# Spreading attention queries from two parts, and making rows of maxima from two TensorE products

### Which function is being tuned?

```python
def feature_map(x): return exp(-square(x) * 0.5)

def mix(x, Wq, bq, Wk, bk, Wv, bv, Wo, bo):        # heads of 8
    q, k, v = feature_map(x @ Wq + bq), feature_map(x @ Wk + bk), x @ Wv + bv
    return (sum(q * k, over each head) * v) @ Wo + bo

def attention(x, wq, wk, wv, wo, bo):
    q, k, v = x @ wq, x @ wk, x @ wv                # 16 heads of 8
    scores = where(key later than query, -inf, einsum('bqhd,bkhd->bhqk', q, k))
    return einsum('bhqk,bkhd->bqhd', softmax(scores / sqrt(8)), v) @ wo + bo

def moe_ff(x, gate_w, w1, w2, w3):
    best, idx = top_k(x @ gate_w, 2)
    weight = softmax(best) placed at idx, 0 elsewhere
    return sum over experts e of weight[e] * ((silu(x @ w1[e]) * (x @ w2[e])) @ w3[e])

x = x + mix(norm(x), ...)
y = norm(x)
a = y + attention(norm(y) * ln1_scale + ln1_shift, ...)
out = x + a + moe_ff(norm(a) * ln2_scale + ln2_shift, ...)
```

### What was edited?

The queries of a chunk were projected twice: once by a weight matrix with each column at every fourth row (`q_unit`, four products), to which the spread of the heads was added with signs, and once compactly (`k_unit`) to get the heads. Now there is only the compact projection, beside the keys in one tile; one ScalarE copy takes the heads of both, one DVE subtraction the rests of both, and `q_spread` places heads and rests by two tables of zeros and ones, eight fp32r products in place of four. The table that ScalarE copies to fp32r is twice as wide; the loaded parameters have nearly the same size as before.

For the rows of maxima, two fp32 transposes per context followed by a ScalarE copy (heads) and a DVE operation (rests) become two fp32 products with the identity and two fp32r products of the negated, rounded maxima, summed in PSUM, followed by one ScalarE copy.

The sum of the output so far with the residual moves from two DVE operations, between `z` and its statistics, to GpSimd (`out_begun`), and GpSimd makes three residual steps instead of four for each half. The estimates of the plan and its constants (`FILL_FIRST`, `CHUNK_FIRST`, `EASE`) change, and with them the order on the engines.

```diff
-FILL_FIRST, CHUNK_FIRST = 25.0, 3.0
-EASE = 0.3
+FILL_FIRST, CHUNK_FIRST = 12.0, 1.0
+EASE = 0.1
...
-    pool("ones", 0, 0.8)
+    pool("ones", 0, 1.1)
...
-        pe("q", c, 0.9, ("turned1", c), *if_(c, ("q_place", c - 1)), *if_(0 < c <= 2, ("q_place_v", c - 1)))
-        pe("q_spread", c, 0.4, ("q_heads", c), ("q", c))
-        pe("k", c, 0.68, ("turned1", c), *if_(c, ("k_rests", c - 1), ("q_heads", c - 1)))
-        pe("v", c, 0.45, ("turned1", c), ("k", c), ("q", c), ("v_out", c - 1) if c else ("values_out", NC - 1))
+        pe("k", c, 0.68, ("turned1", c), *if_(c, ("k_rests", c - 1)))
+        pe("v", c, 0.45, ("turned1", c), ("k", c), ("v_out", c - 1) if c else ("values_out", NC - 1))
+        pe("q_spread", c, 0.6, ("k_rests", c), ("signs", 0), *if_(c, ("q_place", c - 1)), *if_(0 < c <= 2, ("q_place_v", c - 1)))
         if c == 0:
-            act("signs", c, 0.5, ("values_out", 0))
-        act("q_heads", c, 0.22, ("k", c), *if_(c, ("q_spread", c - 1)))
-        act("q_place", c, 0.5 * PLACED_BY_ACT[c], ("q_spread", c), ("signs", 0), ("zero_queries", 0), ("zero_queries", 1))
+            act("signs", c, 0.95, ("values_out", 0))
+        act("q_place", c, 0.5 * PLACED_BY_ACT[c], ("q_spread", c), ("zero_queries", 0), ("zero_queries", 1))
         if PLACED_BY_ACT[c] < HG:
             dve("q_place_v", c, 0.6 * (HG - PLACED_BY_ACT[c]), ("q_spread", c), ("zero_queries", 0), ("zero_queries", 1))
-        act("k_heads", c, 0.3, ("k", c))
+        act("k_heads", c, 0.4, ("k", c))
         act("v_out", c, 0.27, ("v", c), )
-        dve("k_rests", c, 0.35, ("k_heads", c))
+        dve("k_rests", c, 0.47, ("k_heads", c))
...
-        pe("scores", n, 0.06 + w / 2300, ("q_place", t), ("q_place_v", min(t, 1)), ("k_rows", t),
+        pe("scores", n, 0.02 + w / 2400, ("q_place", t), ("q_place_v", min(t, 1)), ("k_rows", t),
...
-        pe("turn_max", c, 0.25, ("max_spread", c), *if_(c == 0, ("q_place", NC - 1)))
-        act("max_heads", c, 0.35, ("turn_max", c), *if_(c >= 2, ("max_rows", c - 2)))
-        dve("max_rows", c, 0.4, ("max_heads", c), *if_(c >= 2, ("max_placed", c - 2)))
+        pe("turn_max", c, 0.4, ("max_spread", c), *if_(c == 0, ("q_place", NC - 1)))
+        act("max_rows", c, 0.35, ("turn_max", c), *if_(c >= 2, ("max_placed", c - 2)))
...
-        pe("exponents", e, 0.05 + w / 2300 + (0.03 + n * BLOCK / 2000 if CAUSAL[m] else 0.0), ("max_placed", c),
+        pe("exponents", e, 0.02 + w / 2400 + (0.03 + n * BLOCK / 2400 if CAUSAL[m] else 0.0), ("max_placed", c),
...
-        dve("z", h, 0.66, ("project", h), ("residual_moved", h), ("residual_moved", 1))
+        dve("z", h, 0.36, ("project", h), ("residual_moved", h), ("residual_moved", 1))
+        pool("out_begun", h, 0.7, ("z", h))
...
-        dve("combine", m, 0.53, ("down", m), ("gating", 3 * h + 2), *if_(m == EXPERTS, ("z", 1)))
+        dve("combine", m, 0.53, ("down", m), ("gating", 3 * h + 2), *if_(e == 0, ("out_begun", h)))
...
-        wq_s, wk_s, wv_s, wo_s, fbo_r = (later[:, BLOCK + i * D:BLOCK + (i + n) * D]
-                                         for i, n in ((0, NG), (NG, 1), (NG + 1, 1), (NG + 2, 1), (NG + 3, 1)))
-        end = BLOCK + (NG + 4) * D
+        wq_s, wk_s, wv_s, wo_s, fbo_r = (later[:, BLOCK + i * D:BLOCK + (i + 1) * D] for i in range(5))
+        end = BLOCK + 5 * D
         gate_s = later[:, end:end + EXPERTS]
-        is_max_rest, max_sign = (later[:, end + EXPERTS + n:end + EXPERTS + n + 1] for n in range(2))
-        wqc_s = later[:, end + EXPERTS + 2:end + EXPERTS + 2 + D]
-        signs_f = later[:, end + EXPERTS + 2 + D:end + EXPERTS + 2 + D + NG * P]
+        rows_f = later[:, end + EXPERTS:end + EXPERTS + 2 * NG * P]
...
-        kparts = sb("kparts", [P, 3, SEQ])
-        signs_s = sb("signs_s", [P, NG * P])
+
+        parts = sb("parts", [P, 2, NC, W + WQ])
+        rows_s = sb("rows_s", [P, 2, NG * P])
         kop, qop = sb("kop", [P, NG, SEQ]), sb("qop", [P, NG, SHARE, OWN])
         vop = sb("vop", [P, NT, HEADS, HD + 1])
         probs = [sb(f"probs{i}", [P, HG * BANK]) for i in range(NB)]
-        qhead = sb("qhead", [P, WQ])[:, :]
+
+        key_ones = probs[0][:, 0:SEQ]
         rowmax = sb("rowmax", [P, NG, HG, TQ])
         first_max = sb("first_max", [P, NG, HG, TH])
 
         spread = [sb(f"spread{i}", [P, TH, MAX_ROWS + SHARE]) for i in range(2)]
-        maxheads, maxrows = ([sb(f"{n}{i}", [MAX_ROWS, HALF]) for i in range(2)] for n in ("maxheads", "maxrows"))
+
+        relief = [sb(f"relief{i}", [P, TH, MAX_ROWS + SHARE]) for i in range(2)]
+        maxrows = [sb(f"maxrows{i}", [MAX_ROWS, HALF]) for i in range(2)]
         unread = [sb(f"unread{i}", [P, BANK], BF16) for i in range(2)]
         recip = sb("recip", [P, TQ, HG])
-        y0, xy0 = (flat[0:BLOCK, (8 + 4 * n) * W:(12 + 4 * n) * W].rearrange("p (t d) -> p t d", t=NT) for n in range(2))
-        yo, xyo = sb("yo", [P, TQ, D]), sb("xyo", [P, TQ, D])
+        y0 = flat[0:BLOCK, 8 * W:12 * W].rearrange("p (t d) -> p t d", t=NT)
+        yo, xown = sb("yo", [P, TQ, D]), sb("xown", [P, TQ, D])
...
+                    g_.tensor_copy(identr[:, :].bitcast(F32R), ident[:, :])
...
-                        (xy0[:, at, :], mine, y0[:, at, :], ALU.add))[step]
+                        (y0[:, at, :], y0[:, at, :], wide(fbo_r[0:BLOCK, :].unsqueeze(1)), ALU.add))[step]
...
+                def out_begun(h):
+                    pool.wait_ge(sem("z"), h + 1)
+                    for moved in residual_in:
+                        pool.wait_ge(moved, 16 * 4)
+                    g_.tensor_tensor(xo[:, tiles_of(h), :], z[:, tiles_of(h), :], xown[:, tiles_of(h), :], ALU.add)\
+                        .then_inc(sem("out_begun"), 1)
...
-                    to = slice(c * W, (c + 1) * W)
                     dve.wait_ge(sem("k_heads"), c + 1)
-                    v.tensor_tensor(kparts[:, 1, to].bitcast(F32R), bK[:, 0:W], kparts[:, 0, to], ALU.subtract)\
+                    v.tensor_tensor(parts[:, 1, c, :].bitcast(F32R), bK[:, 0:W + WQ], parts[:, 0, c, :], ALU.subtract)\
                         .then_inc(sem("k_rests"), 1)
...
-                def max_rows(c):
-
-                    dve.wait_ge(sem("max_heads"), c + 1)
-                    if c >= 2:
-                        dve.wait_ge(maxrows_in[c - 2], 16)
-                    v.scalar_tensor_tensor(maxrows[c % 2][:, :].bitcast(F32R), misc[0:MAX_ROWS, 0:HALF],
-                                           is_max_rest[0:MAX_ROWS], maxheads[c % 2][:, :], ALU.mult, ALU.subtract)\
-                        .then_inc(sem("max_rows"), 1)
...
                     v.tensor_tensor(z[:, tiles_of(h), :], o, yo[:, tiles_of(h), :], ALU.add).then_inc(sem("z"), 1)
-                    v.tensor_tensor(xo[:, tiles_of(h), :], o, xyo[:, tiles_of(h), :], ALU.add).then_inc(sem("z"), 1)
...
-                    a.copy(signs_s[:, :].bitcast(F32R), signs_f).then_inc(sem("signs"), 1)
+                    a.copy(rows_s[:, :, :].bitcast(F32R), rows_f.rearrange("p (n x) -> p n x", n=2)).then_inc(sem("signs"), 1)
...
-                def q_heads(c):
-                    act.wait_ge(sem("k"), c + 1)
-                    if c:
-                        act.wait_ge(sem("q_spread"), c)
-                    a.copy(qhead.bitcast(F32R), bK[:, W:W + WQ]).then_inc(sem("q_heads"), 1)
-
                 def k_heads(c):
                     act.wait_ge(sem("k"), c + 1)
-                    a.copy(kparts[:, 0, c * W:(c + 1) * W].bitcast(F32R), bK[:, 0:W]).then_inc(sem("k_heads"), 1)
+                    a.copy(parts[:, 0, c, :].bitcast(F32R), bK[:, 0:W + WQ]).then_inc(sem("k_heads"), 1)
...
-                    step = 2 * SHARE + 1
-                    for part in range(2):
-                        to = spread[c % 2][:, :, part * SHARE:part * SHARE + MAX_ROWS]
-                        to = to.rearrange("p t (a x) -> p t a x", a=HG // SHARE)[:, :, :, 0:(SHARE - 1) * step + 1:step]
-                        last = a.copy(to, rowmax[:, g, :, tiles_of(h)].rearrange("p (a b) t -> p t a b", b=SHARE))
-                    last.then_inc(sem("max_spread"), 1)
-
-                def max_heads(c):
+                        act.wait_ge(sem("spread_cleared"), c + 3)
+
+                    def places(b):
+                        return b[c % 2][:, :, :].rearrange("p t (i x) -> p t i x", i=HG)
+                    own_max = rowmax[:, g, :, tiles_of(h)].rearrange("p i t -> p t i").unsqueeze(3)
+                    a.copy(places(spread)[:, :, :, 0:SHARE + 1:SHARE], own_max.to_broadcast([P, TH, HG, 2]))
+                    a.mul(places(relief)[:, :, :, SHARE:SHARE + 1].bitcast(F32R), own_max, -1.0).then_inc(sem("max_spread"), 1)
+
+                def max_rows(c):
+
                     act.wait_ge(sem("turn_max"), c + 1)
                     if c >= 2:
-                        act.wait_ge(sem("max_rows"), c - 1)
-                    a.activation(maxheads[c % 2][:, :].bitcast(F32R), misc[0:MAX_ROWS, 0:HALF], ACT.Copy,
```

(94 more changed lines are left out.)

15 lines of the change are left out of this document (3 added, 12 removed).

### Where does the old version spend its time?

One profiled execution on the slowest core, in us unless ns is written; L12 is line 12 of the kernel. 1 busy time (PEld: TensorE's weight loads), 2 busy tenths in 40 slices (PEclk: granted clock), 3 DMA queues, 4 the chain that ended last, 5 costly groups with the idle time before them and its releaser, 6 DMA issues.

```text
span 158.7 us, 3626 instructions; the slowest of 8 cores (155.7 to 158.7 us)
## 1 busy us (share of the span) xinstructions
PE 148.7 (94%) x1184; PEld 107.2 (68%) x1184; DVE 116.2 (73%) x426; ACT 97.9 (62%) x227; POOL 49.5 (31%) x81
## 2 busy tenths in 40 slices
PE   7998999999999999999999999999999987899980
PEld 2365888885655655565557666656767986899980
DVE  6783988898999977899999769852223589946660
ACT  6846577668987856357577767956866564323310
POOL 7692120179999900000101111103113353100000
PEclk9999999999999999999999999999999999999997
DMA  3486996302000031000000000000000000100001
GB/s 86 134 229 208 306 363 218 132 28 99 12 12 8 12 87 45 8 0 6 4 4 6 0 8 0 4 2 8 4 0 2 4 0 0 33 4 0 2 0 37
DMA packets 5235, 8.41 MB, mean 53 GB/s; under 512 B 608, under 2 KB 4448, under 8 KB 4832
## 3 DMA queue, kind: packets, MB, share of 16 engines
q1 hardware_dynamic: 5072, 7.84, 15.6%
q10 hardware_dynamic: 144, 0.33, 0.7%
HBM read 5.02 MB, written 0.26 MB: 33 GB/s over the span
## 4 chain that ended last, share of the span: by engine, by line
PE 79%; DMA 8%; DVE 6%; issue 2%; ACT 2%; DVEq 0%
PE ps L1241 14%; PE ps L1365 13%; PE ps L1278 11%; PE ps L1303 11%; PE ps L1387 9%; DMA hidden_s<-later_params 5%; DMA xs<-x 3%; PE ps L1184 3%; PE ps L1285 2%; DVE unread L783 2%; PE ps L1120 2%; PE ps L1157 1%; PE ps L1263 1%; PE ps L1150 1%; PE ps L1215 1%
## 5 line engine op out<-in xcount | busy, mean ns | idle before, releaser
L1054 ACT ACTIVATE probs<-ps 128x512 f32<-128x512 f32 (+1 forms) x80 | 42.2, 554 | 15.8 <-PE ps L1285 9.2
L783 DVE CUSTOM_DVE_ANT_0 unread<-ps,hidden_s 128x512 bf16<-128x512 f32 (+1 forms) x64 | 37.2, 615 | 3.4 <-PE ps L1241 3.2
L1241 PE MATMUL ps<-kop,qop 128*128 128x512 f32 (+1 forms) x96 | 37.2, 425 | 0.7 <-DVE rowmax L783 0.5
L1278 PE MATMUL ps<-qop,kop 128*128 128x512 f32 (+1 forms) x80 | 30.9, 416 | 0.2 <-ACT probs L1054 0.2
L658 POOL TENSOR_TENSOR w_s<-shared 128x256 f32<-128x256 f32 x16 | 11.7, 733 | 38.0 <-DVE shared L911 25.7
L1241 PEld LDWEIGHTS ps<-kop,qop 128*128 128x128 f32 x96 | 17.3, 190 | 7.8 <-DVE rowmax L783 3.8
L783 DVE CUSTOM_DVE_ANT_0 unread<-ps,hidden_s,first_max 128x256 bf16<-128x256 f32 (+1 forms) x32 | 18.7, 606 | 3.4 <-PE ps L1241 3.2
L1303 PE MATMUL ps<-probs,vop 128*9 128x256 f32 (+3 forms) x384 | 20.1, 327 | 0.2 <-ACT probs L1054 0.2
L1365 PE MATMUL ps<-h_head,w_head 128*128 128x256 f32 x64 | 19.6, 307 | 0.5 <-DVE w_s L918 0.5
L1278 PEld LDWEIGHTS ps<-qop,kop 128*128 128x128 f32 x80 | 14.9, 190 | 5.1 <-ACT probs L1054 2.6
L1387 PE MATMUL ps<-w_s 128*128 128x128 f32 x128 | 17.3, 278 | 0.8 <-DVE shared L931 0.8
(11 more groups left out here) (136 smaller groups left out, 248.1 us busy)
## 6 DMA issues: line engine op xcount, KB each, us to landing
w_s<-w SPq DMA_DIRECT2D x3, 1024.0 KB, 9.8
kop<-kparts SPq DMA_DIRECT2D x12, 128.0 KB, 2.1
hidden_s<-later_params SPq DMA_DIRECT2D x1, 997.0 KB, 7.6
xs<-x SPq DMA_DIRECT2D x4, 128.0 KB, 4.4
kop<-kparts SPq DMA_DIRECT2D x1, 512.0 KB, 8.4
mix_s<-mix_params ACTq DMA_DIRECT2D x1, 323.5 KB, 4.5
qop<-maxrows SPq DMA_DIRECT2D x8, 32.0 KB
yo<-shared SPq DMA_DIRECT2D x4, 64.0 KB, 2.3
```

The lines of the kernel that those rows point to most:

```text
L783: v.tensor_tensor_reduce(out=unread[n % 2][:, 0:end - at], in0=max_b[n % MAX_BANKS][:, 0:end - at], in1=hidden[:, SEQ - W * (t + 1) + at:S ...
L1054: a.activation(probs_of(m)[:, i:i + n, at:at + w], exp_b[e % EXP_BANKS][:, 0:n * w].rearrange("p (i q) -> p i q", i=n), ACT.Exp, scale=SCALE)\
L1241: t_.matmul(max_b[n % MAX_BANKS][:, 0:end - at], queries_of(g, i, slice(t * P, (t + 1) * P)), keys_of(g, i, slice(at, end)), start=True, s ...
L1278: last = t_.matmul(to, kop[:, g, (j + s) * P:(j + s + 1) * P].bitcast(F32R), qop[:, g, i:i + n, h * HALF + first:(h + 1) * HALF].bitcast(F ...
```

### How long did it take before?

| quantity | value |
|---|---|
| time, median of 3 runs (lowest to highest) | 159.85 us (159.04 to 160.17) |
| the profiled execution: its time, span of its slowest core | 160.41 us, 158.7 us |
| spans of the eight cores | 155.7 to 158.7 us |
| granted TensorE clock, mean of each core | 0.987 to 1.000 |
| busy: PE, PEld, DVE, ACT, POOL | 94%, 68%, 73%, 62%, 31% |
| DVE busy in 10 to 20 us, 20 to 30 us | 6.75 of 10, 8.63 of 10 us |
| DVE busy in 40 to 50 us, 60 to 80 us, 80 to 100 us | 9.99 of 10, 17.88 of 20, 16.75 of 20 us |
| PE busy in 60 to 80 us, 80 to 100 us, 100 to 120 us | 19.43, 20.00, 19.75 of 20 us |
| ScalarE copy of the query heads (line 1008), 128x128 | 4 of 0.27 us |
| DVE key rests (line 762), 128x256 | 0.43 us |
| DVE sum of output and residual (line 820), 128x256 | 2 of 0.41 us |
| two transposes of a context's maxima (line 1263), in the chain | 0.25 to 0.34 us |

### What did the forecast say?

PE was taken to bound most of the span (94% busy), with DVE beside it from 40 to 100 us. Terms 1.2 + 1.5 - 1.6 + 0.1 + 1.0 gave 2.2 us faster: 157.7 us, range 155.0 to 160.8.

### Faster or slower?

Change in run time: +3.3%.

The changed kernel took 165.26 us (164.19 to 165.94) against 159.55 us before: a ratio of 1.0334, 95% interval 1.029 to 1.0378, so slower by 3.3%. The ratio is estimated from the fast executions alone (in some, a whole die runs slower); the quotient of the two medians is 1.0358, inside the same interval. 157.7 us had been forecast.

A forecast was written before the change was run, and what follows sets the result against it.

The forecast's parts named there:

- the price of the turn of the maxima: Maxima stage, TensorE: four products replacing two transposes cost about 0.64 us a context, 0.35 more, 2.8 us in eight.
- the strongest way to the other side: Full 2.8 us for the maxima, no shorter chunk chain, nothing from the new order, table's 0.4 us: about 162 us.
- The discount on that price: Maxima stage: part of the 2.8 us falls where PE waits for the maxima, so 1.6 us counted as lost.
- The relief of DVE: Maxima stage: DVE loses eight rests of 0.47 us, 3.8 us; 1.5 us should come back.
- The chunk stage: Before 31 us: PE falls 2.0 us in four chunks; 1.2 us of gain kept after the rests' wait and wider table copy.
- the wait for the rests: Chunk stage: the spread waits for DVE's subtraction (0.43 us before, wider now) instead of a 0.27 us ScalarE copy.
- The plan: New order lets maxima begin while chunks still run, where DVE idles an eighth to a third: 1.0 us gain, least certain.

### Why was the prediction wrong?

**The main cause.** The new way of making the rows of maxima holds TensorE, the engine that bounds this kernel, for 8.5 us of the chain of waits where the two transposes per context held 2.2 us (core 6, at full clock in both; the chain of waits follows the work that ended last back from the end). Put alone into the kernel before, the new rows made it slower by 3.1% (ratio 1.0314, 1.0239 to 1.0389). Taken out of the changed kernel, they took it from 1.0334 to 1.0073 of before. The compact queries spread from two parts and the output sums on GpSimd together made 1.0004. The table gives beside each ratio the mean span of the cores at a granted clock of 0.995 or more, which leaves out what a lower clock adds to the slowest core.

| kernel | ratio to before (95% interval) | mean span at full clock |
|---|---|---|
| before | 1 | 156.7 us (156.6 us beside the last row) |
| before, with the new rows of maxima alone | 1.0314 (1.0239 to 1.0389) | 161.9 us |
| the same with the new queries and output sums | 1.0394 (1.0315 to 1.0473) | 163.5 us |
| the same with the new plan constants: the changed kernel | 1.0334 (1.029 to 1.0378) | 160.9 us |
| changed, the four products of a context grouped by type | 1.0136 (1.0056 to 1.0215) | 159.0 us |
| changed, with the old rows of maxima | 1.0073 (1.0034 to 1.0111) | 157.7 us |
| before, with the new queries and output sums alone | 1.0004 (0.9975 to 1.0032) | 157.4 us |

So at full clock the loss of 4.2 us is 5.2 us for the new rows, 1.6 us for the queries and sums, and 2.6 us back from the constants.

**The step that failed: the price of the turn of the maxima** (of the columns of maxima into rows). The prediction saw this cost and named it the strongest way to the other side, but priced it from the wrong surroundings. It took 0.22 us for an fp32 product and 0.10 us for an fp32r one from long runs of one type (eight instructions of the query projection in 0.89 us, four of the spread in 0.40 us): 0.64 us a context, 0.35 more than the transposes, 2.8 us in eight. (The pair of transposes, read as 0.25 to 0.34 us, takes up to 0.38 us in the chain, and 0.28 us in the mean on core 6.) In the changed kernel the types alternate, and the chain shows 0.34 and 0.18 us, twice: about 1.02 us a context, somewhat more in the first ones, 8.5 us in eight, 6.3 us more than the transposes. What the alternation costs was measured by ordering the same four products fp32, fp32, fp32r, fp32r: 0.79 us a context, and the kernel went from 1.0334 to 1.0136 of before. So of the 6.3 us the prediction had 2.8; the order of the products is 2.2, and the last 1.3 is that even in the grouped order a product costs more here than in the long runs (0.27 and 0.12 us for 0.22 and 0.10). At full clock the order is worth 1.9 of the 4.2 us lost. That it works through the types is argued from the wait of 0.20 us before the fp32r weight loads, twice a context in the one order and once in the other; the grouped order also ends that two products in a row add to one place in PSUM, and this was not tested by itself. The Trainium skill, "FP8 and Floating Point Precision", section "TensorE Precision Notes", says that a true fp32 product makes four passes through the array; the trace agrees, as an fp32 product of 256 columns (line 1126 of the changed kernel) holds the chain for 0.43 us, which is 4 x 256 columns at the granted clock's full level of 2.4 GHz.

**The discount on that price.** Of its 2.8 us the prediction counted only 1.6, as a part would fall where PE waits for maxima. The trace shows hardly any such place: PE is 20.00 of 20 us busy in 60 to 80 us and again in 80 to 100 us of the changed kernel. All 6.3 us stood on the bound engine. In time they were worth 5.0 us when the new rows were put into the kernel before (3.14% of 159.9; 5.2 us at full clock, for 6.0 us more in the chain) and 4.2 us when they were taken out of the changed one (3.2 us at full clock, for 6.6 us less in the chain).

**The relief of DVE.** The prediction gave back 1.5 us for eight rests of 0.47 us that leave DVE. DVE did fall, from 115.93 to 113.42 us busy on core 6, but in the stretch from 30 to 120 us its wait for scores rose from 6.4 to 12.6 us. The stretch was taken as bound by both engines. Once PE had more to do it was bound by PE nearly alone: with the new rows alone 5.2 of the 6.0 us added to the chain came through, so no more than about 0.8 us is left for the relief of DVE. Putting the old rows back is the counter-check: 6.6 us of chain on PE went (1.93 us of transposes in place of 8.51), but only 3.2 us of span at full clock came back; the chain of core 6 then has 1.5 us more on ScalarE, 0.8 us more of issue (time in which an engine waits for nothing that the profile shows) and 1.7 us more in the opening transfers. So the other engines do ask for a part once PE has less to do, and the term was sized for that case.

**The chunk stage.** The prediction expected 2.0 us less on PE and kept 1.2. The products saved less: the projection and its spread, 4.0 + 1.6 us of the chain, became 4.35 us, since eight fp32r products in a row took 1.09 us and not twice 0.40. And the loop from spread to spread grew from 3.4 to 3.9 us, through the DVE queue: the rests of the next chunk stand behind the placing of this one's queries. The ScalarE copy of the table took 1.04 us in the chain for 0.62, as the prediction had it. All of it together, with the output sums, measured 1.0004 (0.9975 to 1.0032), and 0.8 us more of span at full clock where 1.2 us less was forecast; beside the new rows it was 1.6 us more. The first exponentials start 2.6 us later with these parts alone, and most of that is made up behind them; by what is not shown. The prediction named the wait for the rests as a way to the other side and did not count it in its sum.

**The plan.** The prediction gave the new constants 1.0 us. On the kernel with the new rows they are worth more, 163.5 against 160.9 us at full clock (the ratios, 1.0394 and 1.0334, overlap in their intervals). On the kernel with the old rows they give nothing: 1.0 us above before with the new constants, 0.8 us with the old, while the slowest core reads 1.0073 against 1.0004. So what they are worth depends on the rest of the kernel.

**What stays open.** The output sums on GpSimd were not measured apart from the queries. And the clock may have a part in the slowest core's time: in the profiled execution of the changed kernel core 4 was granted 0.70 of the full clock in 30 to 35 us, after PE had been busy for only 3.31 of 5 us in 25 to 30 us. In nine of the 32 executions of kernels with the new queries some core had a mean of 0.979 or less; in 32 executions of the kernels with the old queries the lowest was 0.982. That the longer loop from spread to spread brings this about is not shown.

### What carries over to other kernels?

When one engine is busy 94% of the span, price first what a change adds to that engine, in full, and give work taken off another engine little value until the bound engine is shown to wait for it. Take the price of a product from a place with the same neighbours: an fp32 product between fp32r ones cost half as much again as in the query projection's run of its own type (0.34 against 0.22 us; 0.27 us beside one of its kind), and grouping four products by type gave back 1.9 us of span here. A transposition replaced by a true product is not the same work. And where the slowest core is often one with a lower clock, compare the cores at full clock too before a small difference is put down to the work.

### What did the runs show of the hardware?

- From an fp32 product with weights of 32 columns to an fp32r one, the next weight load started 0.20 us after the loads before it, 16 times in 16, with no wait that the profile shows. From fp32r back to fp32 the gap was 0.07 us, and there was none from fp32 to fp32r in the kernel before, with weights of 128 columns (loads from 27.50 for 0.97 us, the next at 28.39 us). Grouping by type halved the number of these gaps and cut a context's four products from 1.02 to 0.79 us. The Trainium skill, "TensorE: Matmul & The Clock Gate", section "Step-by-step: what each phase is for", says that weight loads are pulled ahead of products in flight. The trace agrees behind the turn: on core 6 the load of line 1264 starts at 62.89 us, while the product of line 1222 runs from 62.84 us for 0.33 us. Before the fp32r loads of the turn it shows the load coming late; the measurement decides here.
- A transposition of 128x32 fp32 held the chain for 0.14 us (2.21 us in 16), an fp32 product of the same shape for 0.34 us between other types and 0.27 us in a pair of its own (0.55 us for two). The Trainium skill, "TensorE: Matmul & The Clock Gate", section "Terms", calls the transpose mode four times faster for fp32; here a transposition was about twice as fast as the product (2.4 times, against one between other types), and the measurement decides.
- Eight fp32r products of 128 columns with 128x128 weights took 1.09 us, 0.136 us each, where four had taken 0.40 us in the kernel before; why the price per product differs is not shown.
